# First attention: the fourth chunk's transposes after the value products

**Profiler page.** How to read it: one execution, slowest core, us unless ns; L and a number is a source line. 1 busy time by engine, 2 the same in 40 slices (tenths; PEclk the granted TensorE clock), 3 DMA queues, 4 the chain that set the end, 5 groups by cost and what they waited for, 6 DMA issues and landing times. The chain is left out here.

```text
span 3096.0 us, 78540 instructions
## 1 busy us (share of the span) xinstructions
PE 2537.2 (82%) x29797; PEld 1646.7 (53%) x29798; DVE 2232.4 (72%) x4645; ACT 2017.5 (65%) x2811; POOL 1525.1 (49%) x935
## 2 busy tenths in 40 slices
PE   6972799999999999999999996069724999995193
PEld 4640477777777777777777775047511333332072
DVE  4754788898989898989889884246564777762263
ACT  3542798889898998988889883047511666673020
POOL 3540777777777777777777771520161000000303
PEclk9986899999999999999999997579955999997596
DMA  5985433432334323343233405111144233313212
GB/s 191 312 277 124 97 84 77 92 79 70 87 79 92 78 69 83 83 92 78 66 86 84 92 14 157 60 51 51 44 137 92 57 64 64 65 34 86 71 48 65
DMA packets 305322, 281.05 MB, mean 91 GB/s; under 512 B 74776, under 2 KB 281144, under 8 KB 304952
## 3 DMA queue, kind: packets, MB, share of 16 engines
q1 hardware_dynamic: 291472, 246.94, 32.7%
q10 hardware_dynamic: 7360, 16.81, 1.6%
q0 software_dynamic: 6144, 12.60, 1.4%
HBM read 193.31 MB, written 82.34 MB: 89 GB/s over the span
## 5 line engine op out<-in xcount | busy, mean ns | idle before, releaser
L1099 POOL TENSOR_TENSOR attention_prob<-attention_prob,attention_side 128x1024 f32<-128x1024 f32 x512 | 1119.4, 2187 | 365.2 <-ACT attention_prob L1192 365.0
L1230 DVE CUSTOM_DVE_ANT_0 attention_prob<-attention_s_ps,attention_away 128x1602 f32<-128x1602 f32 x512 | 935.5, 1827 | 171.4 <-PE attention_s_ps L1142 122.0
L1192 ACT ACTIVATE attention_prob<-attention_prob,attention_lowest 128x1602 f32<-128x1602 f32 x512 | 837.8, 1636 | 129.0 <-DVE attention_lowest L1230 124.8
L1152 PE MATMUL attention_t_ps<-ident,attention_prob 128*128 128x128 f32 (+1 forms) x6656 | 864.7, 278 | 19.6 <-POOL attention_prob L1099 6.9
L1152 PEld LDWEIGHTS attention_t_ps<-ident,attention_prob 128*128 128x128 f32 (+1 forms) x6656 | 716.7, 141 | 216.5 <-issue 177.2
L1203 ACT COPY attention_turned_sb<-attention_t_ps 128x512 f32<-128x512 f32 x1024 | 542.8, 580 | 64.8 <-PE attention_t_ps L1152 64.8
L1166 PE MATMUL attention_o_ps<-attention_turned_sb,attention_values 128*8 128x128 f32 x13312 | 459.1, 273 | 0.0
L1245 DVE TENSOR_TENSOR attention_turned_sb<-attention_t_ps,attention_side_t 128x512 f32<-128x512 f32 (+1 forms) x640 | 427.1, 684 | 18.8 <-PE attention_t_ps L1152 18.8
L1166 PEld LDWEIGHTS attention_o_ps<-attention_turned_sb,attention_values 128*8 128x8 f32 x13312 | 311.7, 89 | 76.9 <-ACT attention_turned_sb L1203 53.7
L837 DVE CUSTOM_DVE_ANT_0 attention1late_waste<-attention1late_a_ps,attention1late_away 128x449 bf16<-128x449 f32 x512 | 298.4, 625 | 58.1 <-PE attention1late_a_ps L709 54.8
L800 ACT ACTIVATE attention1late_prob<-attention1late_b_ps 128x1024 f32<-128x1024 f32 (+1 forms) x256 | 262.2, 1024 | 116.2 <-PE attention1late_b_ps L740 109.4
(11 more groups left out here) (214 smaller groups left out, 2708.1 us busy)
## 6 DMA issues: line engine op xcount, KB each, us to landing
attention_mask<-in_mask SPq DMA_DIRECT2D x32, 800.5 KB, 6.1
k_stack<-context_part SPq DMA_DIRECT2D x48, 400.2 KB, 6.1
attention_side<-in_side SPq DMA_DIRECT2D x32, 512.0 KB, 4.0
v_rows<-context_v_stage SPq DMA_DIRECT2D x16, 832.0 KB, 5.9
attention_values<-v_rows SPq DMA_DIRECT2D x64, 208.0 KB, 2.6
attention_queries<-q_stack SPq DMA_DIRECT2D x64, 192.0 KB, 4.4
context_ctx_t<-in_ctx_t ACTq DMA_DIRECT2D x14, 800.5 KB, 7.6
attention_keys<-k_stack SPq DMA_DIRECT2D x64, 150.2 KB
```

Source lines behind the costliest of these rows:

```text
L1099: nc.gpsimd.tensor_tensor(prob[:, n % NSLOT, 0:GT * P], prob[:, n % NSLOT, 0:GT * P], side[:, qt], ALU.mult).then_inc(weighted, 1)
L1152: last = nc.tensor.transpose(t_ps[0:m, bank, j * P:(j + 1) * P], prob[:, (step * HG + j) % NSLOT, kt * P:kt * P + m], ident[:])
L1192: nc.scalar.activation(prob[:, n % NSLOT], prob[:, n % NSLOT], ACT.Exp, bias=lowest[:, u:u + 1], scale=-1.0, accum_out=total[:, u:u + 1]). ...
L1230: nc.vector.tensor_tensor_reduce(prob[:, n % NSLOT].rearrange("p (a k) -> p a k", a=2), s_ps[:, :, 0:HALF], away[:, qt].rearrange("p (a k) ...
```

**Old kernel.**

| what | value |
|---|---|
| median of 3 runs | 3100.21 us (3096.66 to 3108.66) |
| the profiled execution | 3097.75 us, its span 3096.0 us |
| TensorE busy, 1000 to 1400 us | 395.95 of 400 us |
| ScalarE busy, same stretch | 360.41 us |
| VectorE busy, same stretch | 359.76 us |
| GpSimd busy, same stretch | 304.87 us |
| granted TensorE clock, same stretch | 1.00 |

**Computes.**

```python
logits = jnp.einsum('bhqd,bhkd->bhqk', q, k) / jnp.sqrt(dh)
logits = logits + neg[:, None, :, :]
attn = jax.nn.softmax(logits, axis=-1)
attn = attn * group_prob[:, None, :, :]
out = jnp.einsum('bhqk,bhkd->bhqd', attn, v)
```

**Modification.** In the quarter of four chunks (positions 9 to 12 of a step), the order on TensorE was: scores, transposes of 9, 10, 11 and 12, value products of 6, 7 and 8. Now it is: scores, transposes of 9, 10 and 11, value products of 6, 7 and 8, transposes of 12. `TRING` is 3, the number of banks; the other quarters have three chunks and are as before. In one step of four a small projection product falls into this quarter: it followed chunk 12 and now precedes it, on TensorE and on VectorE, and takes its bank in that order.

```diff
             if turn and step < TSTEPS:
-                for pos in range(*GROUP[j]):
+                for pos in range(*GROUP[j])[:TRING]:
                     turn(step * KT + pos)
...
                 for pos in range(*GROUP[i]):
                     value(was * KT + pos)
+            if turn and step < TSTEPS:
+                for pos in range(*GROUP[j])[TRING:]:
+                    turn(step * KT + pos)
             if unit and unit_late and q + AHEAD < TUNITS:
                 unit(q + AHEAD)
```

**Forecast.** In the first attention the four engines were taken to form one loop with TensorE its longest member. From 3100 us, 22 us of removed wait came off and 6 us of costs were added: 3084 us, range 3068 to 3103 us.

**After the run.** The kernel needs nearly the same time, 0.28% less.

| | before | after |
|---|---|---|
| median of 20 runs | 3102.64 us (3096.66 to 3112.51) | 3095.61 us (3086.78 to 3101.93) |
| ratio | | 0.9972, 95% interval 0.9962 to 0.9982 |
| the profiled execution's span | 3096.0 us | 3086.5 us |
| first attention, first to last score pass | 1557.5 us | 1545.8 us |
| TensorE busy, 1000 to 1400 us | 395.95 us | 398.11 us |

A forecast was written before the change was run, and what follows sets the result against it.

The forecast's parts named there:

- Step 1: Four-chunk quarter, TensorE: filling the fourth chunk's wait for ScalarE's copy saves 0.23 us in 96 of 128 steps, 22 us.
- Step 2: VectorE's split evictions and TensorE's added switch between values and transposes: most of the delay regained in idle time, loss 6 us.
- the forecast's case for a slower kernel: Late eviction delays VectorE's next score pass 0.15 us every step, not regained: 19 us, giving 3119 us; chance of slower 0.08.
- Step 3: Four-chunk quarter with a projection, one step in four: taken to be without the wait, its transposes 2.08 us; no gain counted.

**Why the prediction had the right wait and forecast too much.**

**The main cause of the outcome.** The change makes the kernel faster by 0.28% (0.18 to 0.38%), because it fills a wait of TensorE for a PSUM bank with value products that were ready. That this wait lies on the path was shown without any reordering: with the order of before and ScalarE's copy out of that bank halved (the rest left stale), the weight load's wait fell from 0.36 to 0.15 us, and the ordinary steps, those without a projection, from 12.055 to 11.838 us. TensorE's quarter with four chunks shortened by as much, from 3.46 to 3.25 us (means of the ordinary steps from 20 to 124), so the gain lies in that quarter and not in what ScalarE saves elsewhere. The change gains less than the wait, because it has costs of its own: lost time on TensorE where the fourth chunk is split off, a later eviction on VectorE and, in one step of four, a new wait of the projection product, which the forecast put at nothing and which lengthens those steps by 0.14 us. 11.7 us are left in the first attention (1557.5 to 1545.8 us).

**Step 1: the wait costs 0.23 us in 96 of 128 steps, 22 us. The right wait, sized too low.** The 0.23 us are the 2.31 us of the sixteen transposes less 2.08 us in a step with a projection, which was taken for a step without the wait. It held a part of it: with ScalarE's copy halved, the transposes of the projecting steps took 1.97 us. Against that, the wait costs an estimated 0.35 us (means 2.314 and 1.967 us), 34 us in the 97 ordinary steps. The 0.216 us a step that the halved copy gave are near 0.23 by the choice of the half: ScalarE's two copies became 0.21 us shorter, and 0.15 us of the wait were left. The Trainium skill, page "TensorE: Matmul & The Clock Gate", section "Step-by-step: what each phase is for", says that weight loads may be pulled ahead of running matmuls while the matmuls themselves stay in program order. The trace agrees: before, the operands of the twelve products were complete at 1012.82 us (1012.13 + 0.69), and the products ran at 1015.07 us, behind the waiting transposes:

```profile
1012.13 0.69 DVE L1245 TENSOR_TENSOR attention_turned_sb<-attention_t_ps,attention_side_t 128x512 f32<-128x512 f32 x1
...
1015.07 0.84 PE L1166 MATMUL attention_o_ps<-attention_turned_sb,attention_values 128*8 128x128 f32 x24
```

**Step 2: the later eviction and the added switch cost 6 us, most of the eviction's delay being regained. Right in kind, sized too low.** In the ordinary steps the change keeps 0.171 of the 0.347 us; 97 times the difference is 17 us. Of that, halving VectorE's eviction of the fourth chunk gave back 0.032 us a step, 3.1 us; the same cut in the kernel before left the steps unchanged, so the change put this eviction on the path. The rest, about 0.14 us a step or 14 us, lies on TensorE, and would be the switch between value products and transposes: the fourth chunk's four transposes, now by themselves, hold it for 0.58 us (1010.04 to the next scores at 1010.62), where four more in an unbroken row add 0.44 us (1.97 for sixteen, with ScalarE's copy halved, less 1.53 for twelve). That is read from the rows; no run took the switch by itself. The eviction was forecast to start 0.15 us after the transposes end; it started 0.04 us after them (1010.04 + 0.65 to 1010.73). VectorE's pass now starts 0.73 us after the scores do, not 0.69 (means of the ordinary steps), far from the 0.15 us beyond before that the forecast's case for a slower kernel needed. But 0.03 of these 0.04 us are lost in each step, so most of the delay was not regained.

The ordinary steps were forecast to gain 22 - 6 = 16 us, and they gained 34 - 17, 16.6 us before rounding. Both terms were 11 to 12 us too low, and the misses cancelled: that the difference came out was luck.

**Step 3: nothing happens in the steps with a projection. This step failed.** The sum put those quarters, one in four, at nothing, as their fourth chunk was taken to have no wait. In them the change also lets the projection precede the fourth chunk, and the three banks are handed out in order: the projection inherits the bank of ScalarE's first copy, and with it the wait. Its weight load starts 0.12 us after that copy ends, and the quarter grows from 3.62 to 3.75 us on TensorE; the late eviction adds some hundredths on VectorE. The projecting steps take 12.55 us in place of 12.41 us. With the move in these steps alone the attention took 1561.6 us, 4.1 us longer than before, and the whole a ratio of 1.0013; with the move in all other steps alone it took 1542.0 us, 15.5 us less than before, and the whole a ratio of 0.9943 (0.9927 to 0.9959), near the 16 us that were forecast. With the projection put behind the fourth chunk the projecting step took 12.32 us and the attention 1539.6 us, so the cost was the projection's place, not the move as such.

The Trainium skill, page "Perfetto Trace Analysis", section "DVE / Act Engine Instruction (TENSOR_ADD, Activation, etc)", puts the reported end of such an instruction where it sends its semaphore update, with the update's way to the other engines outside the reported time. The 0.12 us between the copy's end and the weight load are in keeping with that; no run shows how much of them is the update's way.

**The sum.** Forecast were 16 us. By steps the stretch gave 16.6 - 4.3 (31 x 0.138) = 12.3 us, 11.7 us as measured; the term put at nothing is what the first attention lacks to the forecast. The whole time fell by 7.0 us between medians, which the interval of the ratio widens to 5.6 to 11.8 us; the first attention's 11.7 us lie at its upper end. What is left between the two was not settled: outside that stretch the eight profiled executions took between 1538.5 and 1555.2 us with nearly the same code there. The measured 3095.61 us lie within 3068 to 3103 us, but the likeliest outcome was put at faster by over 0.5% (chance 0.5), and it came out within 0.5% (0.42).

**What to carry to other kernels.**

When a reordering moves one user of a ring of buffers, write down the ring's whole order in every variant of the loop, the rare ones included: whoever steps into the freed place inherits its wait, here the projection in every fourth step. Work moved to hide a wait of one engine arrives later at the next engine; look at how long that engine idled there before counting the whole wait as gain. A variant in which the suspected wait is shortened from the other side (a smaller copy, the order untouched) prices the wait before any rearrangement; look in its trace at how much of the wait is left. A time without the wait has to come from a stretch that shows none: here the 2.08 us taken for it held 0.11 us of the same wait.

**What the runs showed of the hardware that was not expected.**

The part outside the first attention (span less the stretch from first to last score pass) differed by up to 16.7 us between profiled executions of kernels that are alike there, and it went closely with the TensorE clock granted on average in that execution: 1538.5 us at 0.905, 1540.7 us at 0.904, 1544.7 and 1546.1 us at 0.902, 1545.3 us at 0.901, 1548.9 us at 0.900, 1552.3 us at 0.899 and 1555.2 us at 0.897. From 600 to 1800 us, within the first attention, the granted clock was 1.00 before and after, and the step lengths repeat to about 0.02 us from kernel to kernel where nothing was changed. Behind that attention the mean granted clock was 0.80 in the kernel before (1900 to 3096 us) and 0.79 in the execution with 1555.2 us (1878 to 3088 us). Which of the two causes the other in the rest was not tried.
